# The expert loop of a vision mixture-of-experts layer on two row halves of TensorE

**Profiler page.** The page is one execution under the profiler, slowest core; times in us unless marked ns, Lnnn a source line. Parts: engine busy times, 40 slices in busy tenths (PEclk is TensorE's granted clock), DMA queues, the critical chain, the costliest instruction groups (busy, mean ns, idle before and its releaser), DMA issues.

```text
span 583.0 us, 15795 instructions
## 1 busy us (share of the span) xinstructions
PE 522.1 (90%) x5038; PEld 479.6 (82%) x5039; DVE 352.4 (60%) x1093; ACT 163.5 (28%) x367; POOL 158.0 (27%) x165
## 2 busy tenths in 40 slices
PE   3899998788892459999999999999999999979977
PEld 2686485477782349999999999999999999969977
DVE  2546246467846976666666666666666665644665
ACT  1333223446541112222222222222222222212220
POOL 2003000000232213334443343344333433423330
PEclk9999999859956559999999999999999999988998
DMA  9950000000000325687775667877756889997893
GB/s 173 232 131 0 1 2 0 1 3 14 14 13 12 102 56 146 181 241 201 201 197 161 199 189 186 238 182 191 225 163 190 245 249 261 256 242 218 230 274 108
DMA packets 60450, 86.40 MB, mean 148 GB/s; under 512 B 6763, under 2 KB 43854, under 8 KB 60420
## 3 DMA queue, kind: packets, MB, share of 16 engines
q10 hardware_dynamic: 16148, 42.13, 27.2%
q1 hardware_dynamic: 37648, 30.30, 19.5%
q0 software_dynamic: 6624, 13.57, 9.1%
HBM read 78.29 MB, written 7.69 MB: 147 GB/s over the span
## 4 chain that ended last, share of the span: by engine, by line
PE 75%; DMA 10%; DVE 9%; ACT 2%; issue 2%; SPq 1%; DVEq 0%; ACTq 0%
PE ps L461 68%; DMA ew_sb<-in_L_ffn_W_dram 9%; PE ps L799 3%; PE ps L691 2%; DMA pixels<-in_x_dram 2%; DVE place L1534 1%; DVE e_sb L1353 1%; DVE e_max L1351 1%; PE ps L490 1%; ACT e_t L991 1%; SPq L365 0%; ACT e_sb L976 0%; DVE patch_t L330 0%; DVEq L1527 0%; PE ps L637 0%
## 5 line engine op out<-in xcount | busy, mean ns | idle before, releaser
L461 PE MATMUL ps<-xt,ew 96*128 96x128 f32 (+1 forms) x1200 | 148.4, 277 | 3.4 <-DVE xt L1494 2.0
L461 PEld LDWEIGHTS ps<-xt,ew 96*128 96x128 f32 (+1 forms) x1200 | 144.3, 193 | 4.8 <-issue 4.7
L461 PE MATMUL ps<-ew_sb,ht 128*128 x792 | 142.3, 330 | 3.9 <-DMA ew_sb<-in_L_ffn_W_dram 3.9
L461 PEld LDWEIGHTS ps<-ew_sb,ht 128*128 128x128 f32 x792 | 129.5, 193 | 4.4 <-issue 4.4
L1112 POOL DMA_INDIRECT xg<-xn_dram,fetch x70 | 67.0, 958 | 151.9 <-DVE fetch L1547 150.0
L1145 POOL DMA_INDIRECT picks_dram<-o_sb,store x66 | 66.6, 1010 | 84.7 <-ACT o_sb L1060 80.7
L1534 DVE TENSOR_TENSOR place<-slot_rel,cst 98x1024 bf16<-98x1024 f32 x70 | 85.8, 1225 | 2.4
L1060 ACT ACTIVATE o_sb<-ps,gate 128x192 f32<-128x192 f32 x66 | 27.7, 420 | 211.6 <-PE ps L461 208.3
L1540 DVE COPY list_sb<-ps 128x8 f32<-128x8 f32 x70 | 11.6, 166 | 78.5 <-PE ps L461 77.7
L461 PE MATMUL ps<-xt,ew_even 97*128 97x128 f32 (+1 forms) x408 | 53.9, 283 | 1.4 <-DVE xt L1494 1.4
L461 PEld LDWEIGHTS ps<-xt,ew_even 97*128 97x128 f32 (+1 forms) x408 | 51.5, 199 | 1.8 <-DVE xt L1494 1.8
(11 more groups left out here) (233 smaller groups left out, 609.9 us busy)
## 6 DMA issues: line engine op xcount, KB each, us to landing
ew<-in_L_ffn_W_dram ACTq DMA_DIRECT2D x52, 576.0 KB
ew_sb<-in_L_ffn_W_dram SPq DMA_DIRECT2D x32, 576.0 KB, 5.4
ew_even<-in_L_ffn_W_dram ACTq DMA_DIRECT2D x17, 576.0 KB
picks<-picks_dram SPq DMA_DIRECT2D x7, 588.0 KB
pixels<-in_x_dram SPq DMA_DIRECT2D x21, 112.0 KB, 9.7
xg<-xn_dram,fetch POOLq DMA_INDIRECT x70
picks_dram<-o_sb,store POOLq DMA_INDIRECT x66
ew<-in_L_ffn_b_dram ACTq DMA_DIRECT2D x52, 3.0 KB
```

Source lines behind the costliest of these rows:

```text
L461: return pe.matmul(o, lhs, rhs, start=start, stop=stop)
```

**Timings so far.**

| | before |
|---|---|
| time, median of 3 (range) | 589.02 us (580.75 to 592.79) |
| the profiled execution's own time | 584.79 us |
| its span | 583.0 us |
| PE busy / PEld busy | 522.1 us (90%) / 479.6 us (82%) |
| DVE / ACT / POOL busy | 352.4 (60%) / 163.5 (28%) / 158.0 us (27%) |
| mean granted TensorE clock | 0.926 |
| HBM read | 78.29 MB |

**Task.**

```python
glog = xf @ Wg + bg
ggates, gidx = _topk_gates(glog, KG)                      # KG = 2 of G = 4
elog = jnp.einsum('nd,gde->nge', xf, We) + be
egates, eidx = _topk_gates(elog, KE)                      # KE = 4 of E = 8
combine = gw[:, :, None] * ew
for g in range(G):
    h = jax.nn.gelu(jnp.einsum('nd,edm->enm', xf, W1[g]) + b1[g][:, None, :], approximate=False)
    o = jnp.einsum('enm,emd->end', h, W2[g]) + b2[g][:, None, :]
    y = y + jnp.einsum('end,ne->nd', o, combine[:, g, :])
```

**Patch.** The array is used as two halves of 64 rows in every TensorE step of the loop. The 192 features are held as three blocks of 64, twice: rows 0 to 63 of `xt` hold blocks 0, 1, 2 and rows 64 to 127 hold blocks 1, 2, 0. Each half makes the up product of its own 384 hidden units, from three matmuls over 64 rows, into its own PSUM bank. In the down product each half sums its 64 rows of every hidden block in its own bank, and VectorE adds the two while it scales. List and transpose are split in the same way. W1 and W2 are fetched once for each expert into rings of four by SyncE's queue, and ScalarE copies both into one of two buffers for every tile, so that the matmuls have fixed addresses. The bias of W1 moves to the GELU, which becomes six instructions. The arithmetic on the list goes from VectorE to GpSimd, and the output scaling from ScalarE to VectorE. The up product is wholly ahead of the down product of the tile before. The diff, cut to its core:

```diff
-W1_RING = 4
-BEFORE_DOWN = 2
+W_RING = 4
+W1_USE = 2
+KB = DIM // LANE
+TRIO = MC // 2
+HID2 = HIDDEN // 2
...
+    keys = np.zeros((128, 2, LIST_W))
+    keys[:] = (1, TC, 0, TOKENS, 1, 1, 1, 0)
+    keys[:, :, 2] = -(PICKS * TOKENS + np.arange(128)[:, None] + SLOTS * np.arange(2)[None, :])
+    put("keys", keys)
...
-        xt = sb("xt", [DC + 1, 2, KC, SLOTS])
+        xt = sb("xt", [128, 2, KB, SLOTS])
...
-        ew1_even, ew2_sb = sb("ew1_even", [DC + 1, KC, HIDDEN]), sb("ew2_sb", [128, 2, MC * DIM])
+        ew1_use = [sb(f"ew1_use{u}", [128, KB, HID2]) for u in range(W1_USE)]
+        b1_t = sb("b1_t", [128, 2, DC])
...
+        ew1_sb = sb("ew1_sb", [128, W_RING, KB * HID2])
+        ew2_sb = sb("ew2_sb", [128, W_RING, MC * DIM])
+        ew2_use = [sb(f"ew2_use{u}", [128, MC, DIM]) for u in range(W1_USE)]
...
-        ew1_v = ew1.rearrange("g e (k p) m -> (g e) p k m", p=DC)
-        eb1_v = eb1.rearrange("g e m -> (g e) m")
+        ew1_v = ew1.rearrange("g e (k p) (a m) -> (g e) a p k m", p=LANE, a=2)
...
+            def load_w1(e):
+                if e:
+                    sp.wait_ge(ew1_ready, 32 * e)
+                for a in range(2):
+                    sp.dma_start(ew1_sb[a * LANE:(a + 1) * LANE, e % W_RING].rearrange("p (k m) -> p k m", k=KB), ew1_v[e, a]).then_inc(ew1_ready, 16)
 
             def load_w2(e):
-                sp.dma_start(ew2_sb[:, e % 2].rearrange("p (k n) -> p k n", n=DIM), ew2_v[e]).then_inc(ew2_ready, 16)
-
-            load_w2(0)
-            sp.wait_ge(ew2_ready, 16)
-            load_w2(1)
+                if e:
+                    sp.wait_ge(ew2_ready, 16 * e)
+                sp.dma_start(ew2_sb[:, e % W_RING].rearrange("p (k n) -> p k n", n=DIM), ew2_v[e]).then_inc(ew2_ready, 16)
+
+            sp.wait_ge(down_done, NC)
+            for e in range(W_RING):
+                load_w1(e)
+                load_w2(e)
 
...
-            for e in range(2, ALL_E):
-                earlier = sp.value_load(table[0:1, ENDS + e - 2:ENDS + e - 1], min_val=1, max_val=TILES)
-                sp.wait_ge(mm2_done, earlier)
-                sp.wait_ge(ew2_ready, 16 * e)
+            for e in range(W_RING, ALL_E):
+                earlier = sp.value_load(table[0:1, ENDS + e - W_RING:ENDS + e - W_RING + 1], min_val=1, max_val=TILES)
+                sp.wait_ge(w1_copied, earlier)
+                load_w1(e)
+                sp.wait_ge(w2_copied, earlier)
...
+            def list_rows(u):
+
+                for b in range(NC):
+                    for half, rows in halves:
+                        last = mm(ps[:, 4 + half, DIM:DIM + LIST_W], place[rows, u, b], list_col[rows, u, b], b == 0, b == NC - 1)
+                return last
+
             def make_list(tile_no, u):
                 pe.wait_ge(place_ready, tile_no + 1)
-                for b in range(NC):
-                    last = mm(ps[:, 5 - u, 0:LIST_W], place[:, u, b], list_col[:, u, b], b == 0, b == NC - 1)
-                last.then_inc(list_done, 1)
+                list_rows(u).then_inc(list_done, 1)
+
+            def lanes(half):
+                return slice(half * LANE, (half + 1) * LANE)
 
             def turn(u, w):
-                for k in range(KC):
-                    last = pe.transpose(ps[0:DC, 4 + u, k * SLOTS:(k + 1) * SLOTS], xg[:, w, k * DC:(k + 1) * DC], ident)
+
+                for k in range(KB):
+                    for half in range(2):
+                        rows = lanes(half)
+                        last = pe.transpose(ps[:, 4 + half, k * LANE:(k + 1) * LANE], xg[rows, w, k * LANE:(k + 2) * LANE], ident[rows, rows])
                 last.then_inc(xt_done, 1)
 
-            def up(u, w, ms):
-                for m in ms:
-                    o = ps[:, 2 * u + m // 4, (m % 4) * SLOTS:(m % 4 + 1) * SLOTS]
-                    mm(o, ew1_sb[w][0:DC, 0, m * 128:(m + 1) * 128], xt[0:DC, u, 0], True, False)
-                    last = mm(o, ew1_sb[w][:, 1, m * 128:(m + 1) * 128], xt[:, u, 1], False, True)
-                    if m in (3, MC - 1):
-                        last.then_inc(mm1_done, 1)
-
-            def down(u, buffer):
+            def up(u, w, rounds):
+
+                for r in rounds:
+                    for k in range(KB):
+                        for half in range(2):
+                            rows = lanes(half)
+                            last = mm(ps[:, 2 * u + half, r * SLOTS:(r + 1) * SLOTS], ew1_use[w][rows, (k + half) % KB, r * 128:(r + 1) * 128],
+                                      xt[rows, u, k], k == 0, k == KB - 1)
+                if r == TRIO - 1:
+                    last.then_inc(mm1_done, 1)
+
+            def down(u, w):
+
                 for m in range(MC):
-                    last = mm(ps[:, 6 + u, 0:DIM], ht[:, u, m], ew2_sb[:, bass.ds(buffer, 1), m * DIM:(m + 1) * DIM].rearrange("p a n -> p (a n)"),
-                              m == 0, m == MC - 1)
+                    for half in range(2):
+                        rows = lanes(half)
+                        last = mm(ps[:, 6 + half, 0:DIM], ht[rows, u, m], ew2_use[w][rows, m], m == 0, m == MC - 1)
                 last.then_inc(mm2_done, 1)
 
 
             pe.wait_ge(first_place, 1)
-            for b in range(NC):
-                last = mm(ps[:, 5, 0:LIST_W], place[:, 0, b], list_col[:, 0, b], b == 0, b == NC - 1)
-            last.then_inc(first_list, 1)
+            list_rows(0).then_inc(first_list, 1)
 
...
-                            u, w = ring_pos(j, 1, 2), ring_pos(j, 1, W1_RING)
-                            pe.wait_ge(ew1_ready[w], q * (32 * STEP // W1_RING) + 32 * ((j + 1) // W1_RING + 1))
-                            up(u, w, range(1))
-                            e = pe.value_load(table[0:1, bass.ds(t, 1)], min_val=0, max_val=ALL_E - 1)
-                            up(u, w, range(1, BEFORE_DOWN))
+                            pe.wait_ge(w1_copied, t + 2)
+                            u = ring_pos(j, 1, 2)
+                            up(u, ring_pos(j, 1, W1_USE), range(1))
                             make_list(t + AHEAD, ring_pos(j, AHEAD, 2))
-                            pe.wait_ge(fetch_ready, t + AHEAD)
+                            up(u, ring_pos(j, 1, W1_USE), range(1, TRIO))
+                            pe.wait_ge(list_taken, t + AHEAD + 2)
                             w = ring_pos(j, 2, AHEAD)
                             pe.wait_ge(xg_ready[w], q * (16 * STEP // AHEAD) + 16 * ((j + 2) // AHEAD + 1))
+                            pe.sem_inc(pe_turns, 1)
                             turn(ring_pos(j, 2, 2), w)
-                            u = ring_pos(j, 0, 2)
-                            pe.wait_ge(ht_ready, t * 2 + 2)
-                            pe.wait_ge(ew2_ready, e * 16 + 16)
-                            pe.wait_ge(o_ready, t + 1)
-                            down(u, e % 2)
-                            up(ring_pos(j, 1, 2), ring_pos(j, 1, W1_RING), range(BEFORE_DOWN, MC))
+                            pe.wait_ge(ht_ready, t * MC + MC)
+                            pe.wait_ge(w2_copied, t + 1)
+                            pe.wait_ge(o_ready, t + 2)
+                            down(ring_pos(j, 0, 2), ring_pos(j, 0, W1_USE))
 
             pe.wait_ge(tiles_over, 2)
             pe.wait_ge(b2_zero, 4)
...
+            def copy_w1(slot, buffer):
+                act.copy(ew1_use[slot][:].rearrange("p k m -> p (k m)"),
+                         ew1_sb[:, bass.ds(buffer, 1)].rearrange("p a m -> p (a m)")).then_inc(w1_copied, 1)
+
+            def copy_w2(slot, buffer):
+                act.copy(ew2_use[slot][:].rearrange("p m n -> p (m n)"),
+                         ew2_sb[:, bass.ds(buffer, 1)].rearrange("p a n -> p (a n)")).then_inc(w2_copied, 1)
+
...
-            def gelu(tile2, u):
-                act.wait_ge(mm1_done, tile2 + 1)
-                act.activation(ht[:, u, 0:4].rearrange("p m s -> p (m s)"), ps[:, 2 * u, 0:4 * SLOTS], ACT.Gelu).then_inc(ht_ready, 1)
-                act.wait_ge(mm1_done, tile2 + 2)
-                act.activation(ht[:, u, 4:MC].rearrange("p m s -> p (m s)"), ps[:, 2 * u + 1, 0:(MC - 4) * SLOTS], ACT.Gelu).then_inc(ht_ready, 1)
-
-            def load_w1(tile, u):
-                e = act.value_load(table[0:1, bass.ds(tile, 1)], min_val=0, max_val=ALL_E - 1)
-                act.dma_start(ew1_sb[u][0:DC], ew1_v[bass.ds(e, 1)].rearrange("a p k m -> p (a k) m")).then_inc(ew1_ready[u], 16)
-                act.dma_start(ew1_sb[u][DC:DC + 1, KC - 1, :], eb1_v[bass.ds(e, 1), :]).then_inc(ew1_ready[u], 16)
+            b1_cols = b1_t[:].rearrange("p a c -> p (a c)")
+
+            def gelu(tile, u, e):
+
+                act.wait_ge(mm1_done, tile + 1)
+                for m in range(MC):
+                    half, r = divmod(m, TRIO)
+                    act.activation(ht[:, u, m], ps[:, 2 * u + half, r * SLOTS:(r + 1) * SLOTS], ACT.Gelu,
+                                   bias=b1_cols[:, bass.ds(e * MC + m, 1)]).then_inc(ht_ready, 1)
+
```

(193 more changed lines are left out.)

57 lines of the change are left out of this document (22 added, 35 removed).

**After the run.** Change in run time: +10.7%.

The change made the kernel slower: 646.98 us (median of four, 646.36 to 649.08) against 586.85 us for the kernel before (580.75 to 592.79), a ratio of 1.107 with a 95% interval of 1.097 to 1.117. The forecast was 563 us, 546 to 594. A ratio leaves out executions in which the granted clock stayed lower than in the others of the same kernel, so it can differ a little from the quotient of the medians.

What follows compares the result with a forecast made beforehand. TensorE was taken to bound the expert loop: up 2.1, list and turn 0.44, down 1.96, ideal 4.5 us, plus 0.2 makes 4.7 a tile. Gaining 0.38 us over 66 tiles, 25 us, gave 563 us, range 546 to 594.

Steps and rivals of the forecast that it cites:

- In the expert loop TensorE decides the time; the other engines wait for it.: Expert loop before the change: TensorE runs without a gap, 5.08 us a tile, and the other engines wait.
- TensorE at 4.7 us a tile with pairs of 64 rows: Expert loop after the change: ideal 4.5 us a tile plus 0.2, gaining 0.38 us on each of 66 tiles.
- the old up product as 2.8 us: Up product in the old 5.08 us tile: about 2.8 us, to become 9/12 of that, 2.1 us.
- the 0.2 us added for doubled instructions and imperfect pairs: TensorE's tile in the expert loop: 0.2 us put on the ideal 4.5, making 4.7.
- The attention's small matmuls: Attention: 48 records of 32 rows and 49 columns took 0.75 us, cited as support that the two halves run at once.
- ScalarE at about 4.6 us a tile, just inside: Expert loop: six GELUs 1.66 us and two copies 2.27, together 3.9, about 4.6 with table reads and waits.
- VectorE at about 4.4 us: Expert loop: place, token copy and two output operations come to about 4.4 us a tile.
- Fewer fetches of W1: Late in the loop: W1 fetched 32 times instead of 69, perhaps returning 2 or 3 us of DMA stalls.
- The strongest way to the slower side: Expert loop: bad pair overlap in the down product or ScalarE's chain exceeding the tile; 5.4 us a tile, about 608 us.
- the chance of 0.15 for slower: Whole kernel: chance 0.15 of slower by over 2%, against 0.66 for faster by over 2%.

**Why the prediction was wrong.**

The main cause is GpSimd. The change gave it six small steps for every tile, beside the issue of the gather and of the scatter. Each step is short, 0.18 to 0.22 us, but each waits 0.17 us for the one before it, and the two indirect DMA issues take 1.03 us with 0.80 and 0.63 us ahead of them. GpSimd thereby needs 5.41 us a tile by itself, and another 0.64 us in which it is blocked by VectorE's `place`. Between 300 and 500 us the kernel before went through 39 tiles, 5.13 us each, and the changed one through 33, 6.06 us each. 66 tiles of 0.93 us are 61 us; the kernel lost 60. It is shown from both sides: with these steps put back on VectorE and all else as changed the kernel took 580.3 us instead of 647.0, with only three of them put back 567.6 us, and with these steps moved to GpSimd in the kernel before, and nothing else changed, it took 645.2 us instead of 583.2.

Point by point:

- **"In the expert loop TensorE decides the time; the other engines wait for it."** True of the kernel before. The step that failed is to carry this over to the kernel after without a sum for GpSimd. The forecast added up ScalarE and VectorE for the new kernel and left GpSimd out, although the diff gave it six instructions per tile with a semaphore wait behind nearly each. The page before had it 27% busy, and the prediction does not mention it. GpSimd's sum for the new kernel would have been the 5.41 us above, already more than the 5.08 of the kernel before.
- **TensorE at 4.7 us a tile with pairs of 64 rows.** The size was right: 4.68 us early in the loop, and 4.76 us (4.85 on average) with three steps back on VectorE. The parts fit less well. The forecast read the old up product as 2.8 us, but it ran from 400.00 to the list at 402.68, 2.68 us; with 2.8 its three parts add up to 5.20 us and not to the tile's 5.08, and with 2.68 the tile, ahead of the 0.2 us that the forecast added, is 4.4 us instead of 4.5. Up took 2.1 us early in the loop (224.89 to 227.19, less 0.2 for the list) where 9/12 of 2.68 are 2.0, the down product 2.03 (401.68 to 403.71 in the kernel after) where it had taken 1.96, and waits for the token copy fill most of the rest. So the 0.2 us added for doubled instructions and imperfect pairs met the total partly by luck. The attention's small matmuls, at 16 ns a record where 42 would follow from their columns, had been good evidence that parts of the array run at once. The Trainium skill, TensorEngine Tiling (Array Packing), Key Properties, says that different tiles of the array can load weights and multiply in parallel. The trace agrees: 36 records of 128 columns took these 2.1 us, where 24 full-height ones took 2.7 and 36 at that rate would take 4.0.
- **ScalarE at about 4.6 us a tile, just inside.** It had 4.0 us of work where 3.9 had been added up, and did not set the pace in any run; with its work unchanged a tile went down to 4.76 us.
- **VectorE at about 4.4 us.** With the list steps on GpSimd it was busy only 3.1 us a tile, and had slack. With all six back on VectorE a tile took 5.13 us and TensorE waited for the token copy. So there was a reason to take steps off VectorE, but all six at once were too many for an engine on which each costs more.
- **Fewer fetches of W1.** HBM reads fell from 78.3 to 58.1 MB. While GpSimd set the pace this could not show in the time, and no run here tells its part by itself.
- **The strongest way to the slower side.** It named bad overlap of the pairs, or ScalarE's chain growing longer than the tile, at 608 us. Neither happened. The direction was wrong for a cause that was not among the rivals, so the chance of 0.15 for slower was too small.
- **The granted clock** in the loop fell from 1.00 to 0.93 to 0.95. This followed TensorE's pauses: with the steps back on VectorE the same matmuls ran at 1.00. It did not set the time: with the six steps moved to GpSimd in the kernel before, a tile took the same 6.06 us at 0.98 and 0.95.

**What to carry to other kernels.**

When a change moves instructions to an idle engine, add up that engine's whole tile: each small step with the gap to the one that depends on it, each DMA issue with the gap before it, and only then compare with the tile of the engine that sets the pace. A low busy share says little for an engine whose steps depend on one another, since the gaps are not counted as busy: here 46% busy was the bottleneck. Splitting a chain between two engines can beat either engine alone: three steps on each gave 567.6 us, where all six on GpSimd gave 647.0 and all six on VectorE 580.3.

**What the hardware showed that I had not expected.**

- **An operation of VectorE stops GpSimd.** A `term` of 0.22 us took 0.70 on average where it met the 1.23 us of `place`, a cast of 0.18 us up to 1.27, and a scatter issue of 1.03 us up to 1.98. With `place` cut into four operations of 0.43 us the added waiting went from 0.64 to 0.14 us a tile and the kernel from 647.0 to 614.6 us. The Trainium skill, SBUF — State Buffer, in "SBUF: two separate sides", says that a VectorE operation with two inputs in SBUF and a GpSimd operation that reads SBUF exclude each other for the length of the instruction, whichever starts first. The trace agrees for the steps that start inside `place`, which has both inputs in SBUF. What had begun before `place` was not lengthened: of the 20 scatter issues that met one in the kernel after, the 12 that started inside it took 1.72 us on average and the 8 that had started before it 1.03. In the kernel before, all 39 gather issues between 300 and 500 us overlapped a `place`, had begun before it (399.35 against 399.91 in one tile) and took 0.96 us each. Nor did those issues hold `place` up: with 0.26 to 0.40 us of the issue still to run it started 0.03 us behind VectorE's operation before it and took 1.23 us, as it does with GpSimd idle. So for an issue that comes first the exclusion does not show; the measurement decides here.
- **Gaps, not durations, make GpSimd dear.** Start to start, a dependent step cost 0.36 to 0.40 us on GpSimd, against 0.19 us on VectorE for the same formulas (402.04, 402.23, 402.42 in the run with all steps on VectorE). Before each gather stood another 0.80 us behind the cast that it depends on.
